# A selective-scan layer on one core: the places of the hand-over instructions in every engine's order moved

## The diff under test

It gives other nominal times to the hand-overs, and through them another order on the engines' queues. `NS` is 16 steps, the nominal length of a group. Evacuations of x, of the y sums and of the small projection, the taps, the turned y, D times u, the projections, the output's matmuls and VectorE's adding of products into the sums through TensorE move, most of them by a fraction of a step, some by a step or more. `part` was the place in sixteenths; the steps' own instructions are now placed through named constants. The instructions, their operands and the buffers stay the same, and so does every wait on a semaphore beyond its place.

```diff
--- before.py
+++ after.py
@@ -40,19 +40,26 @@
 LN_SET, SILU_SET = "natural_log_exp_and_others", "silu_and_others"
-WINDOWS = (5.25, 14.25)
+ACC_DVE, ACC_POOL = 2.07, 3.07
+
+
+DECAY = 0.88
+TIMES_B, TIMES_C = 2.0, 1.38
+
+
+WINDOWS = (5.12, 14.25)
 FIRST_WINDOW = 2.25
 def norm_at(b, j):
-    return (-96 if b == 0 else -24 - PERIOD if b == 1 else 38.5 - 2 * PERIOD) + .5 * j
-
-
-
-NORM_LOAD = (-8.5, -8.5, -5.6, -5.9)
-NORM_STAT = (-5, -5.1, -3.9, -4)
-NORM_APPLY = (-1.4, -1.3, .1, .3)
+    return (-96 if b == 0 else -24 - PERIOD if b == 1 else 38.75 - 2 * PERIOD) + 0.56 * j
+
+
+
+NORM_LOAD = (-8.5, -8.5, -6.1, -6.15)
+NORM_STAT = (-5.62, -5.1, -3.65, -4.0)
+NORM_APPLY = (-1.4, -0.3, 0.1, 1.05)
 def x_at(b, i):
@@ -61,7 +68,7 @@
         return -88 + 8 * i
     if b == 1:
         return (.65, 8.9, 10.7, 16.65, 24.9, 26.7, 32.65, 40.47)[i] - PERIOD
-    return (-6 + (i + 1) // 2) * NS + (4.7 if i == 1 else .65 if i % 2 else 9.25 if i == 0 else 8.9)
+    return (-6 + (i + 1) // 2) * NS + (3.95 if i == 1 else 1.21 if i % 2 else 11.25 if i == 0 else 9.03)
 def taps_at(b, i):
@@ -69,7 +76,7 @@
         return x_at(b, i) + 2.5
     if b == 1 and i in (1, 4, 7):
         return x_at(b, i) + 1.5
-    return (x_at(b, i) // NS) * NS + (5.6 if x_at(b, i) % NS < 4 else 6.4 if x_at(b, i) % NS < 6 else 14.6)
+    return (x_at(b, i) // NS) * NS + (6.72 if x_at(b, i) % NS < 4 else 7.15 if x_at(b, i) % NS < 6 else 14.72)
 def x_silu_at(b, i):
@@ -84,7 +91,7 @@
     if b == 0 and i < 4:
         return (-5, -3, 3, 3.5)[i]
-    return (i // PAIR - 1) * NS + 3.2 if i % 2 else (i // PAIR - 2) * NS + 9.9
+    return (i // PAIR - 1) * NS + 4.2 if i % 2 else (i // PAIR - 2) * NS + 10.09
 def z_silu_at(b, i):
@@ -96,7 +103,7 @@
 def ffn_at(b, j):
     if b == 0:
         return (11.2, NS + 4.4, NS + 11.2, 2 * NS + 4.4)[j]
-    return (j - 2) * NS + 11.2
+    return (j - 2) * NS + 11.45
 def ffn_silu_at(b, j):
@@ -104,20 +111,20 @@
     return first + (WINDOWS[0] if ffn_at(b, j) - first < 5 else WINDOWS[1])
-XP = -14.2
+XP = -16.7
 def dt_at(i):
-    return (i // PAIR - 1) * NS + (7.7, 8.4)[i % PAIR]
+    return (i // PAIR - 1) * NS + (7.7, 8.28)[i % PAIR]
 def out_at(j):
-    return PERIOD + j * NS + 4.6
+    return PERIOD + j * NS + 5.16
 def y_back_at(i):
-    return (i // PAIR + 1) * NS + (2.2, 3)[i % PAIR]
+    return (i // PAIR + 1) * NS + (1.45, 3.62)[i % PAIR]
 BEGIN, END = -112, PERIOD + NS
@@ -362,7 +369,7 @@
             def front(b, now):
                 for i in range(DT):
                     for k in range(KT):
-                        if now == slot(x_at(b, i) + .25 * k):
+                        if now == slot(x_at(b, i) + 0.22 * k):
                             if k == 0:
                                 if i == 0:
                                     e.wait_ge(n_xnt.sem, n_xnt.upto(b, TT))
@@ -378,7 +385,7 @@
                                 mm.then_inc(n_in.sem, 1)
                                 begun["x"] += 1
                 for i in range(DT):
-                    if now == slot(XP + .4 * (i // 2)):
+                    if now == slot(XP + 0.27 * (i // 2)):
                         if i == 0:
                             e.wait_ge(n_sz.sem, begun["z"])
                             e.wait_ge(n_tap.sem, n_tap.upto(b, (TAPS - 1) * DT))
@@ -405,7 +412,7 @@
                 for i in range(DT):
                     t, p = i // PAIR, i % PAIR
-                    if now == slot(t * NS + (1.6, 1.65)[p]):
+                    if now == slot(t * NS + (1.91, 1.98)[p]):
                         e.wait_ge(n_du.sem, n_du.upto(b, i + 1))
                         if b > 0 or t > 0:
                             e.wait_ge(n_yts.sem, n_yts.upto(b, i - 1))
@@ -415,7 +422,7 @@
                         mm.then_inc(n_dua.sem, 1)
                 for i in range(DT):
                     for k in range(KT):
-                        if now == slot(z_at(b, i) + .35 * k):
+                        if now == slot(z_at(b, i) + 0.04 * k):
                             if k == 0:
                                 if b == 0 and i == 0:
                                     e.wait_ge(n_xnt.sem, n_xnt.upto(1, TT))
@@ -474,7 +481,7 @@
                                 mm.then_inc(n_ffn.sem, 1)
                 for j in range(TT):
                     for i in range(DT):
-                        if now == slot(out_at(j) + .38 * i):
+                        if now == slot(out_at(j) + 0.48 * i):
                             if i == 0:
                                 if final(b):
                                     e.wait_ge(n_g.sem, n_g.upto(b, DT))
@@ -492,10 +499,13 @@
             e.wait_ge(p_ident, 16)
             for now in TIMES:
                 step, part = divmod(now, PARTS)
-                if part in (12, 14) and 0 <= step - 1 < STEPS and not pooled(step - 1):
-                    accumulate(step - 1, part // 2 - 6)
-                if part in (1, 3) and 0 <= step - 3 < STEPS and pooled(step - 3):
-                    accumulate(step - 3, part // 2)
+                for i in range(PAIR):
+                    k, at = divmod(now - slot(ACC_DVE + .125 * i), PARTS)
+                    if at == 0 and 0 <= k < STEPS and not pooled(k):
+                        accumulate(k, i)
+                    k, at = divmod(now - slot(ACC_POOL + .125 * i), PARTS)
+                    if at == 0 and 0 <= k < STEPS and pooled(k):
+                        accumulate(k, i)
                 if now == slot(x_at(0, 0) - 1.5):
                     e.wait_ge(p_wout, 2 * 16)
@@ -559,7 +569,7 @@
             def front(b, now):
                 for i in range(DT):
-                    if now == slot(x_at(b, i) + 1.3):
+                    if now == slot(x_at(b, i) + 2.05):
                         e.wait_ge(n_in.sem, n_in.upto(b, i + 1))
                         if b == 1 and i == 0:
                             e.wait_ge(p_fadd, FACTORS - 1)
@@ -569,7 +579,7 @@
                         w = i * TAPS + TAPS - 1
                         e.activation(ug[:, ring(b, i), :], x_bank(b, i)[:, :], ACT.Identity, bias=ch[:, 0, i:i + 1],
                                      scale=cw[:, w:w + 1]).then_inc(n_tap0.sem, 1)
-                if now == slot(XP + 1.6):
+                if now == slot(XP + 1.79):
                     e.wait_ge(n_xproj.sem, n_xproj.upto(b, 1))
                     e.wait_ge(n_delta.sem, n_delta.upto(b, 0))
                     if b == 0:
@@ -577,7 +587,7 @@
                     e.copy(sp[1][0:NX, :], pb[NX:2 * NX, :]).then_inc(n_half.sem, 1)
                 for i in range(DT):
                     t = sp[i % 2]
-                    if now == slot(dt_at(i) + .4):
+                    if now == slot(dt_at(i) + 0.4):
                         e.wait_ge(n_dt.sem, n_dt.upto(b, i + 1))
                         if b * DT + i >= 4:
                             e.wait_ge(n_decay, (b * PERIOD + i // PAIR * NS - NS) * PAIR)
@@ -591,7 +601,7 @@
                             e.wait_ge(n_xturn.sem, n_xturn.upto(b + 2, 2))
                         e.activation(t[:, :], pf[:, :], ACT.Abs, bias=ch[:, 1, i:i + 1],
                                      scale=1.0).then_inc(n_abs.sem, 1)
-                    if now == slot(dt_at(i) + .9):
+                    if now == slot(dt_at(i) + 0.9):
                         e.wait_ge(n_abs.sem, n_abs.upto(b, i + 1))
                         e.activation(t[:, :], t[:, :], ACT.Exp, scale=-1.0).then_inc(n_exp.sem, 1)
                     if now == slot(dt_at(i) + 1.4):
@@ -601,7 +611,7 @@
             def back(b, now):
                 for i in range(DT):
                     t, p = i // PAIR, i % PAIR
-                    if now == slot(t * NS + (-5.6, -5.1)[p]):
+                    if now == slot(t * NS + (-3.6, -3.53)[p]):
                         e.wait_ge(n_u.sem, n_u.upto(b, i + 1))
                         if b > 0 or t > 0:
                             e.wait_ge(n_dua.sem, n_dua.upto(b, i - 1))
@@ -611,7 +621,7 @@
                             e.wait_ge(n_xturn.sem, n_xturn.upto(1, TT))
                         e.activation(du[:, p, :], ug[:, ring(b, i), :], ACT.Identity, bias=0.0,
                                      scale=ch[:, 2, i:i + 1]).then_inc(n_du.sem, 1)
-                    if now == slot((t + 1) * NS + (1.1, 1.2)[p]):
+                    if now == slot((t + 1) * NS + (2.1, 2.17)[p]):
                         done = b * PERIOD + (t + 1) * NS
                         e.wait_ge(n_accd, dves(done))
                         e.wait_ge(n_accp, pools(done))
@@ -636,8 +646,10 @@
                     for i in range(DT):
                         e.wait_ge(p_h, i + 1)
                         e.copy(fold_b[i], src[i % 3][:, :]).then_inc(p_hcopy, 1)
-                if part in (2, 10) and 0 <= step + 1 < STEPS:
-                    decay(step + 1, part // 8)
+                for i in range(PAIR):
+                    k, at = divmod(now + slot(DECAY) - 8 * i, PARTS)
+                    if at == 0 and 0 <= k < STEPS:
```

(19 more changed lines are left out.)

## The program it belongs to

```python
def _selective_scan(u, delta, A, Bm, Cm, D, z):
    def step(state, inp):
        dt_t, u_t, B_t, C_t = inp
        dA = jnp.exp(dt_t[:, :, None] * A[None])
        dBu = (dt_t * u_t)[:, :, None] * B_t[:, None, :]
        state = state * dA + dBu
        y_t = jnp.einsum('bdn,bn->bd', state, C_t)
        return (state, y_t)
    _, ys = jax.lax.scan(step, state0, xs)
    y = jnp.moveaxis(ys, 0, 2)
    y = y + D[None, :, None] * u
    return y * jax.nn.silu(z)

xn = _layernorm(x, axis=-1)
xz = jnp.einsum('bld,ed->bel', xn, W_in)
x_, z = jnp.split(xz, 2, axis=1)
x_ = silu(depthwise_causal_conv_4_taps(x_, conv_w) + conv_b)
x_dbl = jnp.einsum('bdl,ed->ble', x_, W_x)          # dt_r (32), B (16), C (16)
delta = softplus(jnp.einsum('blr,dr->bdl', dt_r, W_dt) + dt_bias)
y = _selective_scan(x_, delta, -exp(A_log), B, C, D, z)
s = (y @ H) @ W_out.T                               # H: Hadamard, folded into W_out ahead of the loop
g = silu(sum over 8 factors of xn @ factor / sqrt(8) + bias)
out = x + s * g
```

## Baseline

| | |
|---|---|
| time, median of 3 runs | 4114.87 us (4114.7 to 4115.45) |
| the profiled execution's own time | 4114.08 us |
| span of its trace | 4112.0 us |
| mean granted clock of TensorE | 0.864 of full speed |
| TensorE matmuls busy | 3331.8 us (81%) |
| TensorE weight loads busy | 1974.4 us (48%) |
| VectorE busy | 3616.9 us (88%) |
| ScalarE busy | 2459.4 us (60%) |
| GpSimd busy | 3571.7 us (87%) |

### Profiler output for the unedited kernel

The page is one execution under the profiler, slowest core; times in us unless marked ns, Lnnn a source line. Parts: engine busy times, 40 slices in busy tenths (PEclk is TensorE's granted clock), DMA queues, the critical chain, the costliest instruction groups (busy, mean ns, idle before and its releaser), DMA issues.

```text
span 4112.0 us, 45522 instructions
## 1 busy us (share of the span) xinstructions
PE 3331.8 (81%) x13840; PEld 1974.4 (48%) x13840; DVE 3616.9 (88%) x4264; ACT 2459.4 (60%) x3680; POOL 3571.7 (87%) x1708
## 2 busy tenths in 40 slices
PE   5777788788887888888887887888878888787877
PEld 2444445444454544545444454444545455454544
DVE  4879889889899998989899898898999889899996
ACT  3556666666666665656655666665666666666653
POOL 3878989889898988979889898888989889899996
PEclk8888888888888888888988888988888888888887
DMA  4444545555455554555555455554555545554553
GB/s 168 154 134 162 170 152 175 159 164 172 151 174 165 160 175 154 173 159 168 167 163 175 149 177 162 160 177 149 172 167 164 173 153 177 155 171 156 171 173 113
DMA packets 362932, 669.54 MB, mean 163 GB/s; under 512 B 40864, under 2 KB 41248, under 8 KB 361408
## 3 DMA queue, kind: packets, MB, share of 16 engines
q1 hardware_dynamic: 362688, 666.63, 51.0%
HBM read 648.64 MB, written 17.83 MB: 162 GB/s over the span
## 4 chain that ended last, share of the span: by engine, by line
PE 39%; DVE 29%; issue 23%; ACT 6%; POOL 2%; DMA 1%; SPq 0%; DVEq 0%; POOLq 0%; ACTq 0%
DVE src L742 13%; PE pf L375 10%; PE px L487 8%; DVE chd L751 7%; PE yt L340 7%; PE pb L436 5%; DVE hp L742 4%; PE pf L400 3%; DVE ug L782 3%; PE pb L390 2%; ACT src L523 1%; POOL dbu L667 1%; PE px L451 1%; ACT sp L592 1%; DVE ug L796 1%
## 5 line engine op out<-in xcount | busy, mean ns | idle before, releaser
L667 POOL TENSOR_TENSOR dbu<-ug,b_rep 128x1024 f32<-128x1024 f32 x1024 | 2406.0, 2358 | 371.3 <-DVE hp L742 236.0
L523 ACT ACTIVATE src<-delta,a_sb 128x512 f32<-128x512 f32 x2048 | 1377.6, 687 | 994.4 <-DVE chd L751 835.4
L742 DVE TENSOR_TENSOR_SCAN src<-src,dbu 128x512 f32<-128x512 f32 x1408 | 1660.9, 1212 | 264.4 <-ACT src L523 258.1
L340 PEld LDWEIGHTS yt<-ident,chd 128*128 128x128 f32 x5632 | 718.0, 153 | 550.4 <-issue 314.3
L340 PE MATMUL yt<-ident,chd 128*128 128x128 f32 x5632 | 844.0, 295 | 148.6 <-DVE chd L751 148.6
L751 DVE TENSOR_TENSOR chd<-src,c_rep 128x512 f32<-128x512 f32 x1408 | 903.2, 674 | 0.0
L742 DVE TENSOR_TENSOR_SCAN hp<-src,dbu 128x512 f32<-128x512 f32 x640 | 750.1, 1204 | 7.0 <-ACT src L523 6.9
L674 POOL TENSOR_TENSOR hp<-hp,c_rep 128x1024 f32<-128x1024 f32 x320 | 754.5, 2358 | 0.0
L375 PE MATMUL pf<-xnt,w_xt 128*128 128x512 f32 x984 | 631.8, 781 | 123.3 <-issue 89.9
L436 PE MATMUL pb<-xnt,w_zt 128*128 128x512 f32 x1008 | 553.4, 656 | 26.7 <-DVE xdbl L789 21.0
L487 PE MATMUL px<-wc_sb,ug 128*128 128x512 f32 x992 | 473.7, 597 | 0.8 <-DVE ug L796 0.8
(11 more groups left out here) (81 smaller groups left out, 2413.9 us busy)
## 6 DMA issues: line engine op xcount, KB each, us to landing
b_rep<-bc_dram SPq DMA_DIRECT2D x1024, 256.0 KB, 3.5
c_rep<-bc_dram SPq DMA_DIRECT2D x1024, 256.0 KB, 3.7
w_xt<-in_w_in SPq DMA_DIRECT2D x128, 256.0 KB, 4.0
w_zt<-in_w_in SPq DMA_DIRECT2D x128, 256.0 KB, 4.1
side<-in_x SPq DMA_DIRECT2D x64, 256.0 KB, 3.8
out<-side SPq DMA_DIRECT2D x64, 256.0 KB, 3.8
sp<-in_x SPq DMA_DIRECT2D x32, 256.0 KB, 4.2
du<-in_x SPq DMA_DIRECT2D x32, 256.0 KB, 3.3
```

What stands on the lines that cost most here:

```text
L340: mm = e.matmul(yt[i][:, j, :], data[:, m % 3, i, j * P:(j + 1) * P], ident[:, :], is_transpose=True, start=False, stop=k % NS == NS - 1 a ...
L523: e.activation(src[q % 3][:, :], delta[:, tile % 4, :], ACT.Exp, bias=0.0, scale=a).then_inc(n_decay, 1)
L667: e.tensor_tensor(dbu[:, k % 3, :, :], ug[:, s:s + PAIR, :], b_rep[k % 3][:, None, :].broadcast_to([P, PAIR, TOK]), ALU.mult).then_inc(n_d ...
L742: e.tensor_tensor_scan(to, src[q % 3][:, :], dbu[:, k % 3, i, :], 0.0, ALU.mult, ALU.add).then_inc(n_scan, 1)
```

## Expected

VectorE and GpSimd were taken to set the pace together, with VectorE's idle time the possible gain. Crediting about 60% of its decay waits, 155 us, gave 4115 - 155 = 3960 us, range 3860 to 4090 in 8 of 10 cases.

## On the chip

New time over old: 0.927, so faster.

| | before | after |
|---|---|---|
| time, median of 4 | 4114.78 us (4113.83 to 4115.45) | 3813.28 us (3811.94 to 3818.13) |
| span of the trace | 4112.0 us | 3811.2 us |
| mean granted clock of TensorE | 0.864 | 0.921 |
| VectorE busy | 3616.9 us (88%) | 3616.5 us (95%) |
| GpSimd busy | 3571.7 us (87%) | 3567.6 us (94%) |

The ratio after to before is 0.927, interval 0.9254 to 0.9286: 301 us less. The busy time of VectorE and GpSimd is the same to 5 us; most of their idle time is gone.

The account below looks back on a forecast made before the run.

Parts of the forecast that it names:

- the direction: Whole kernel: faster with chance 0.81, within 0.2% 0.05, slower 0.14.
- the main wait: VectorE waiting for ScalarE's decays: two thirds of its idle time, 65.9 us in 1000, at 32 places, up to 5.5 us.
- the size: Whole kernel: 155 us less, from 4115 to 3960 us.
- the share of y: At TensorE's second turn of y: VectorE's product 0.75 step sooner shrinks the 6.68 us stand by about 2.9 us per group.
- VectorE's idle time is all there is to win: Steady part: no work is removed, so 24.5 idle us per 250 are the limit, about 380 us.
- ScalarE's stand at x: ScalarE, in order before the evacuation of x, waits for TensorE's projection, 267.3 us in all, making decays late.
- the later evacuation: Evacuation of x asked for 0.75 step later, giving another 2.9 us of slack.
- The term that was mis-sized: VectorE's waits for decays: about 60% of 66 us per 1000 credited, 40 x 3.9 = 155 us.
- 5.8 us of slack: Earlier product for y and later evacuation of x together, said to cover the longest wait of 5.5 us.
- a new stop of TensorE: At the turn of y, now before its evacuation in TensorE's order: perhaps 2 us per group, counted against the gain.
- the prediction's chain: TensorE stands at the second turn of y, so x's projection is late, ScalarE waits, and VectorE waits for decays.

## Review

### Why the prediction had the direction and the main wait right, and the size and the share of y wrong

**The main cause.** The 301 us (4114.8 to 3813.3) are idle time of VectorE that ended. VectorE is the engine with the most work, and two thirds of its idle time were waits for decays, which ScalarE makes. ScalarE stood in order before something that was not ready: first of all the evacuation of x, whose projection TensorE had not finished. The largest single piece is the move of that evacuation from 1.3 to 2.05 steps behind its projection, together with its taps (the two were not separated): alone on the kernel before it gave 189 us of the 301 (3925 us), and ScalarE's wait for the projection fell from 267.3 to 67.2 us. With everything moved this wait is 15.0 us.

That the time is VectorE's idle time is seen in the distance from one batch to the next (from the first and last start of the small projection's sum, divided by 15) and VectorE's busy share from 2000 to 3000 us:

| kernel | us per batch | VectorE busy | product |
|---|---|---|---|
| before | 248.0 | 0.902 | 223.7 |
| before, evacuation of x and taps later | 236.5 | 0.947 | 224.0 |
| before, all moves but those of x and y | 240.7 | 0.934 | 224.8 |
| after, evacuation of x and taps back | 233.6 | 0.960 | 224.2 |
| after | 228.0 | 0.983 | 224.2 |

The second row's trace is of an execution of 3938 us, 13 us above the median. The product, VectorE's work per batch in us, is the same within 0.5% in all five; 20.0 us per batch over 15 distances are 300 us. Two thirds of the work are the scan. The trace of the kernel after has a scan of 512 elements at 1208 ns and a product of the same size at 671 ns. The Trainium skill, "DVE: opcode table, instruction layouts, handler registers and perf-mode slots", section 6, "Datapath and trigger behaviour", says that the scan's feedback makes it run at half throughput; by the whole instruction the trace has a factor of 1.80, in line with it.

**What was right.** That VectorE's idle time is all there is to win (24.5 us in 250); that two thirds of it are waits for decays, and that ScalarE's stand at x is behind many of them; that the later evacuation takes much of this away; that the kernel becomes faster.

**The term that was mis-sized.** The prediction credited about 60% of the waits for decays, 40 of 66 us in 1000, and came to 155 us. Measured in the same stretch, 50 of the 65.9 us went (to 16.1). Beside that it left out the idle time of VectorE that does not end with a decay: the waits for the taps' input, the small projection's sum and the output's product, 13.0, 8.6 and 6.4 us in 1000 before, and none listed after. Together 81 us of VectorE's idle time in 1000 went (98.0 to 16.7), twice the 40 credited, and the gain too is twice the 155 us. It also counted 5.8 us of slack, from x and y together, against a longest wait of 5.5 us (from 2000 to 3000 us; 7.3 us in the whole span); the half of it that comes from x alone already gave 189 us, more than was credited to both. The prediction put the whole idle time at 380 us; the lower end of its range, 3860 us, allowed for 255 us of that (67%), and 301 us (79%) went.

**The step that failed: the share of y.** The prediction held that TensorE is late with x because it stands at the second turn of y until VectorE has multiplied the first one, and that the earlier product would free it by 2.9 us in each group, half of the slack. With the hand-over of y alone moved, the kernel took 4096 us, 18 us less. TensorE's stand of 219.0 us for that product went (0.9 us was left; the second turn itself also comes 0.62 step later, which the prediction did not count), but x was not there sooner: TensorE stood 130.4 us at the turns of y for ScalarE's evacuation of y and 221.4 us for GpSimd's products (111.3 before), and ScalarE's wait for x rose from 267.3 to 300.7 us. With x moved first, y even costs 25 us (3925 to 3950). The prediction's caution, a new stop of TensorE of perhaps 2 us per group at the turn of y, was right for y alone: 130.4 us in 64 stops are 2.0 us each. With everything moved 40.7 us were left of it.

**The parts overlap and need one another.** Take x as the evacuation of x with its taps, y as the evacuation of the sums with D times u, the turns and VectorE's adding of products, and the rest as all other moves. x is worth 189 us alone, 146 on top of y, 92 on top of the rest and 89 as the last. y is worth 18 us alone and 107 as the last; the rest 101 alone and 137 as the last. The sum of the three alone is 308 us, near the 301, by chance: x and the rest overlap (189 + 101 against 194 together), y and the rest help one another (18 + 101 against 212). Only the eight combinations together show this. Of the rest, the times of the normalisation, put back alone, cost 48 us, and the small projection with the output 12 us.

**Why y counts once the rest is there.** The rest moves the projection of z behind the turns of y in TensorE's order. With everything moved but y, TensorE stands 173.1 us at the second turn of y, ScalarE stands 144.6 us for z (22.6 us after, 38.2 us before), and VectorE stands up to 4.49 us right behind, for a decay that ScalarE makes after it. That is the prediction's chain from the turn of y over TensorE and ScalarE to VectorE, but at the evacuation of z and not at that of x. This is read from the waits; no run moves z alone, so its share of the 107 us is not measured.

**The clock was not the main cause.** TensorE's idle 6.68 us before the second turn of y was followed by matmuls at half clock in the kernel before (columns: the stretch, its length, busy time of TensorE, weight loads, VectorE, ScalarE, GpSimd, granted clock, DMA share, GB/s):

```profile
2508.00:2512.00 4.00, 3.22 (x7) 1.92 (x8) 3.96 (x9) 1.54 (x3) 3.16 (x2) 0.50 0.39 138
```

0.50 is 1.2 GHz of the 2.4. The Trainium skill, "TensorE: Matmul & The Clock Gate", section "What's actually happening", has idleness throttle the array to half its pulses and activity release it; the trace agrees with this level after the idle time. The mean clock rose from 0.864 to 0.921. But the time does not follow it: with the small projection and the output put back in the kernel after the clock is 0.888 and the time 3826 us, with the evacuation of x and its taps alone moved it is 0.887 and the time 3925 us, and with the normalisation put back in the kernel after it is 0.920 and the time 3861 us, 48 us more at the clock of the kernel after. In single stands the clock has a share: in the projection of x that ScalarE stood for during VectorE's longest wait for a decay between 2000 and 3000 us before, 5.49 us, four matmuls took 3.75 us where four take 1.88 us in the kernel after. How much of the 301 us that is in all was not measured.

### What to carry to other kernels

When the engine with the most work waits for a helper, look at what the helper was standing before, not only at what it does: in this kernel the decay behind the evacuation of x did not need x and waited for it all the same. Placing that evacuation 0.75 of a step later, with its taps, gave 189 of the 301 us. Judge such moves in combination, since a stop that is moved away can reappear at the next hand-over (of x, of z, of the normalisation here), and count all idle time of the bounding engine in the estimate, not only its largest entry.

### What the runs showed that was not expected

A move that is a loss in one order is a gain in another: moving the hand-over of y costs 25 us where only x is moved, and gives 107 us where all else is. The fastest kernel is the one in which TensorE stands longest before GpSimd's products, 387.0 us, up to 6.6 us at a time. With all moves but those of x and y, TensorE's wait before the second turn of y was still 210.0 us of 219.0, and the gain 101 us.
